# A graph message-passing layer: the edge stage written out with constant waits, the bias of p added by VectorE, one load of the source numbers, and two pairs of banks for the search rows

**Trace summary.** How to read it: one execution, slowest core, us unless ns; L and a number is a source line. 1 busy time by engine, 2 the same in 40 slices (tenths; PEclk the granted TensorE clock), 3 DMA queues, 4 the chain that set the end, 5 groups by cost and what they waited for, 6 DMA issues and landing times.

```text
span 1120.6 us, 19431 instructions
## 1 busy us (share of the span) xinstructions
PE 1025.6 (92%) x4817; PEld 509.6 (45%) x4817; DVE 614.9 (55%) x2137; ACT 850.2 (76%) x1379; POOL 758.9 (68%) x839
## 2 busy tenths in 40 slices
PE   7899694999999999999999999999999999999587
PEld 6777342444444444444444444444443444434365
DVE  7121666457544764467545754476444654446575
ACT  4322695788889888888888888988999999998122
POOL 6560077777777777777777777777777777777474
PEclk9766698999999999999999999999999999999699
DMA  7510144344333433344333433344334444334133
GB/s 280 177 46 0 39 126 127 94 128 129 114 110 106 134 118 106 101 134 125 106 104 122 125 117 109 106 136 125 99 108 129 136 120 120 103 123 128 48 99 103
DMA packets 73086, 127.69 MB, mean 114 GB/s; under 512 B 25105, under 2 KB 26130, under 8 KB 73058
## 3 DMA queue, kind: packets, MB, share of 16 engines
q1 hardware_dynamic: 47778, 75.98, 19.1%
q0 software_dynamic: 24992, 51.23, 17.8%
q10 hardware_dynamic: 288, 0.13, 0.1%
HBM read 63.11 MB, written 60.95 MB: 111 GB/s over the span
## 4 chain that ended last, share of the span: by engine, by line
PE 72%; DVE 8%; issue 6%; ACT 5%; POOL 4%; DMA 4%; DVEq 1%; SPq 0%; ACTq 0%; POOLq 0%
PE ps L1025 59%; ACT hots L557 4%; PE ps L980 3%; PE ps L978 3%; DVE ps L774 2%; DVE runm L784 2%; POOL gath L444 2%; PE ps L998 2%; POOL gath L410 2%; PE ps L1000 2%; DMA gath<-m_tab,last_i 2%; PE ps L965 1%; ACT pm L566 1%; PE ps L1011 1%; DMA gath<-q_tab,src_idx 1%
## 5 line engine op out<-in xcount | busy, mean ns | idle before, releaser
L410 POOL DMA_INDIRECT gath<-q_tab,src_idx x732 | 691.1, 944 | 313.7 <-issue 191.4
L557 ACT ACTIVATE hots<-src_b,hot_bias 128x512 fp8e4<-128x512 int32 x1225 | 769.0, 709 | 116.3 <-PE ps L1025 109.4
L1025 PE MATMUL ps<-hots,pieces 128*128 128x512 fp8e4 x3675 | 821.7, 380 | 28.3 <-ACT hots L557 20.3
L1025 PEld LDWEIGHTS ps<-hots,pieces 128*128 128x128 bf16 x3675 | 348.4, 98 | 472.0 <-issue 80.8
L784 DVE SCALAR_TENSOR_TENSOR runm<-runm,keep,ps 128x128 f32<-128x128 f32 x832 | 282.9, 340 | 23.3
L774 DVE SCALAR_TENSOR_TENSOR ps<-ps,w_sb,gath 128x128 f32<-128x128 f32 x732 | 241.5, 352 | 95.6 <-DMA gath<-q_tab,src_idx 87.6
L774 DVE SCALAR_TENSOR_TENSOR ps<-ww_b,w_sb,ps 128x128 f32<-128x128 f32 x100 | 32.8, 351 | 273.8 <-PE ps L1011 273.8
L444 POOL DMA_INDIRECT gath<-m_tab,last_i x49 | 46.9, 957 | 27.8 <-DMA m_tab<-runm 13.2
L998 PE MATMUL ps<-rise_hi,reached 128*128 128x416 bf16 x102 | 35.1, 344 | 31.0 <-DVE below L759 31.0
L759 DVE TENSOR_SCALAR_CACHE_REDUCE below<-ps,node_k 128x832 bf16<-128x832 f32 x51 | 55.0, 1079 | 0.0
L521 ACT COPY pm<-ps 128x896 f32<-128x896 f32 x7 | 6.3, 905 | 51.7 <-PE ps L980 51.7
(11 more groups left out here) (111 smaller groups left out, 426.7 us busy)
## 6 DMA issues: line engine op xcount, KB each, us to landing
m_tab<-runm SPq DMA_DIRECT2D x208, 256.0 KB, 2.1
gath<-q_tab,src_idx POOLq DMA_INDIRECT x732, 2.5
src_b<-in_src_pe_dram SPq DMA_DIRECT2D x25, 256.0 KB
xs<-in_x_dram SPq DMA_DIRECT2D x7, 448.0 KB, 8.8
hT<-runm SPq DMA_DIRECT2D x7, 448.0 KB, 2.8
q_tab<-gath SPq DMA_DIRECT2D x7, 448.0 KB, 2.5
out_dram<-xs SPq DMA_DIRECT2D x12, 256.0 KB, 2.1
src_idx<-in_src_dram SPq DMA_DIRECT2D x52, 8.0 KB
```

The costliest lines, as they stand in the source:

```text
L410: pool.indirect_dma_start(gath[:, s, j, :], None, q_tab, bass.IndirectOffsetOnAxis(src_idx[:, s // HALF, s % HALF * G + j:s % HALF * G + j ...
L557: nc.scalar.activation(hots[:, (k + 1 - slot) % 2, t % HALF_T, :], src_b[:, slot, :], ACT.Abs_reciprocal_sqrt, bias=hot_bias[:, t:t + 1], ...
L1025: last = nc.tensor.matmul(ps_acc[slot], pieces[:, k, t, :], hots[:, (step + 1 - slot) % 2, t % HALF_T, :], start=t == 0 and k == 0, stop=t ...
```

**Timings so far.**

| what | value |
|---|---|
| time, median of 3 runs (lowest to highest) | 1126.96 us (1124.24 to 1127.65) |
| profiled execution: its time, its span | 1122.77 us, 1120.6 us |
| mean granted TensorE clock | 0.948 |
| busy TensorE matmul | 1025.6 us (92%) |
| busy VectorE | 614.9 us (55%) |
| busy ScalarE | 850.2 us (76%) |
| busy GpSimd | 758.9 us (68%) |
| chain that ended last, by engine | PE 72%, DVE 8%, issue 6%, ACT 5%, POOL 4%, DMA 4% |
| one-hot products (L1025): first and last start | 129.3 and 1038.7 us |
| granted clock, 60 to 140 us; 140 to 200 us; 200 to 1020 us | 0.60; 0.89; 1.00 |

**Task.**

```python
# z = relu(layernorm(x)): 6250 nodes x 128; 106250 edges, sorted by edge_dst
Wd, Ws, ww = Wm[:H], Wm[H:2 * H], Wm[2 * H]
msgs = z[edge_dst] @ Wd + z[edge_src] @ Ws + edge_weight[:, None] * ww[None, :] + bm
agg = segment_max(msgs, edge_dst, num_segments=n)
agg = where(deg[:, None] > 0, agg, 0)
hidden = relu(z @ W1[:H] + agg @ W1[H:] + b1)
out = x + hidden @ W2 + b2
```

**Change tried.** The bias bm leaves the TensorE products of p; it is loaded to all partitions, and VectorE, no longer ScalarE, moves p out of PSUM and adds it. The source numbers come in one load instead of two per loop. The edge loops of TensorE, ScalarE and GpSimd are written out, without loop registers, and wait on constants; the one-hot buffers become a ring of 14 with one wait per tile in both directions instead of one per 7 tiles. Search rows alternate between two pairs of banks, so that a row waits for the count of the one two before; counting starts two loops later, and the masking of pm takes 10 tiles per loop instead of 7, over 5 loops. VectorE's message buffers go from 4 to 3 to make room in PSUM. The weights of the tail are loaded later, under a semaphore of their own.

```diff
 GE = G * P
-HALF_T = 7
-STEPS = NT // HALF_T
+RING = 14
 PIECES = 3
-TURN_AT = 4
+TURN_AT = 3
 ROW_AT = (8, 24, 40)
-MASKS = 7
-MASK_FROM = LOOPS - NT // MASKS
+COUNT_FROM = 3
+COUNT_TO = COUNT_FROM + COUNT_LOOPS
+MASKS = 10
+MASK_FROM = COUNT_TO + 1
 ONE = 2.0 ** -6
 STEEP = 2.0 ** 22
-MSGS = 4
+MSGS = 3
...
         pieces = sb("pieces", [P, PIECES, NT, D], BF16)
-        hots = sb("hots", [P, 2, HALF_T, GE], F8)
+        hots = sb("hots", [P, RING, GE], F8)
...
         b2_b = sb("b2_b", [P, D])
-        bm_row = sb("bm_row", [1, D])
+        bm_b = sb("bm_b", [P, D])
...
-        src_idx = sb("src_idx", [P, 2, PER_LOOP // 2], I32)
+        src_idx = sb("src_idx", [P, CH], I32)
...
         ps_qe = ps[:, 2, :].rearrange("p (j f) -> p j f", f=D)
-        ps_row = ps[:, 3:5, 0:HB]
-        ps_chunk = ps[:, 5, 0:NC]
-        ps_sel = ps[:, 5, 64:64 + NT]
-        ps_cmask = ps[:, 5, 128:128 + P]
-        ps_F = ps[:, 5, 256:256 + P]
-        ps_C = ps[:, 5, 384:384 + P]
-        ps_msg = ps[:, 6, :].rearrange("p (j f) -> p j f", f=D)
+        ps_row = [ps[:, 3 + 2 * i:5 + 2 * i, 0:HB] for i in range(2)]
+        ps_chunk = [ps[:, 3 + 2 * i, HB:HB + (NC + 1) // 2] for i in range(2)]
+        ps_sel = ps[:, 3, P:P + NT]
+        ps_cmask = ps[:, 3, 0:P]
+        ps_F = ps[:, 5, 0:P]
+        ps_C = ps[:, 6, 0:P]
+        ps_msg = ps[:, 7, D:4 * D].rearrange("p (j f) -> p j f", f=D)
         ps_ww = ps[:, 7, 0:D]
-        ps_b2 = ps[:, 7, D:2 * D]
+        ps_b2 = ps[:, 6, 0:D]
         ps_fix = [ps[:, i, :].rearrange("p (j f) -> p j f", f=D) for i in range(2)]
         ps_aggT = [ps[:, 2 + i, :] for i in range(2)]
...
-            def load_indices(i, half):
-                sp.dma_start(src_idx[:, half, :],
-                             src_pj[:, bass.ds(i * PER_LOOP + half * (PER_LOOP // 2), PER_LOOP // 2)]
-                             ).then_inc(src_idx_in[half], 16)
-            load_indices(0, 0)
-            load_indices(0, 1)
+            sp.dma_start(src_idx[:, :], src_pj).then_inc(src_in, 16)
             sp.dma_start(dst_sb[:, :], dst_pj).then_inc(edges_in, 16)
-            sp.dma_start(w_sb[:, :], ew.rearrange("(p j) -> p j", p=P)).then_inc(edges_in, 16)
...
                     keep_h(g + 1)
                 store_q(g)
-            with nc.allow_non_contiguous_dma(reason="one entry for each partition"):
-                sp.dma_start(b1_col[:, :], b1.rearrange("(f a) -> f a", a=1)).then_inc(weights_in, 16)
             sp.dma_start(wd[:, :], Wm[0:D, :]).then_inc(weights_in, 16)
-            sp.dma_start(bm_row[:, :], bm.rearrange("(a f) -> a f", a=1)).then_inc(weights_in, 16)
-            sp.dma_start(b2_b[:, :], b2.rearrange("(a f) -> a f", a=1).broadcast_to([P, D])).then_inc(weights_in, 16)
-            sp.dma_start(w1a[:, :], W1[0:D, :]).then_inc(weights_in, 16)
-            sp.dma_start(w1b[:, :], W1[D:2 * D, :]).then_inc(weights_in, 16)
-            sp.dma_start(w2[:, :], W2).then_inc(weights_in, 16)
+            sp.dma_start(bm_b[:, :], bm.rearrange("(a f) -> a f", a=1).broadcast_to([P, D])).then_inc(weights_in, 16)
...
-            def gather_group(i, s, last=False):
-                pool.wait_ge(src_idx_in[s // HALF], 16 * (i + 1))
-                pool.nop(nofuse=True)
+            pool.wait_ge(src_in, 16)
+            def gather_group(i, s):
                 for j in range(G):
+                    col = i * PER_LOOP + s * G + j
                     pool.indirect_dma_start(gath[:, s, j, :], None, q_tab,
-                                            bass.IndirectOffsetOnAxis(
-                                                src_idx[:, s // HALF, s % HALF * G + j:s % HALF * G + j + 1], 0)
-                                            ).then_inc(last_gathered[j] if last else gathered[s], 16)
-            for s in range(SLOTS):
-                gather_group(0, s)
-            def gather_loop(i, last):
+                                            bass.IndirectOffsetOnAxis(src_idx[:, col:col + 1], 0)
+                                            ).then_inc(last_gathered[j] if (i, s) == (LOOPS - 1, SLOTS - 1)
+                                                       else gathered[s], 16)
+            for i in range(LOOPS):
                 for s in range(SLOTS):
-                    if s == PS:
+                    if i and s == PS:
                         continue
-                    pool.wait_ge(edge_step, (i - 1) * (OPS * SLOTS) + OPS * (s + 1))
-                    pool.nop(nofuse=True)
-                    gather_group(i, s, last and s == SLOTS - 1)
-            with pool.Fori(1, LOOPS - 1) as i:
-                gather_loop(i, False)
-            gather_loop(LOOPS - 1, True)
+                    if i:
+                        pool.wait_ge(edge_step, (i - 1) * (OPS * SLOTS) + OPS * (s + 1))
+                    gather_group(i, s)
             for s in range(SLOTS):
...
-            def take_p(g):
-                act.wait_ge(p_made, g + 1)
-                nc.scalar.copy(pm[:, g * TG:(g + 1) * TG, :],
-                               ps_p[:, 0:TG * D].rearrange("p (t f) -> p t f", f=D)).then_inc(p_taken, 1)
             high_piece(0)
             high_piece(1)
             for g in range(NTG):
                 mid_piece(g)
-                take_p(g)
                 if g + 2 < NTG:
                     high_piece(g + 2)
...
-            def keep_columns(i, slot, first=False):
-                if first:
+            act.wait_ge(node_made, 2)
+            def keep_columns(i):
+                if i == 1:
                     act.wait_ge(edge_step, OPS * (PS + 1))
-                act.wait_ge(hot_used, i * STEPS)
-                nc.scalar.copy(gath[:, PS, :, :].rearrange("p j f -> p (j f)"), ps_acc[slot]).then_inc(qT_kept, 1)
-            def hot_group(i, h, slot, first=False, second=False, masks=False, last=False):
-                act.wait_ge(src_b_in[slot], 16 * (h + 1))
-                for k in range(STEPS):
-                    if k == 1 and not first:
-                        keep_columns(i - 1, 1 - slot, second)
-                    if not first or k >= 2:
-                        act.wait_ge(hot_used, (i - 1) * STEPS + k - 1)
-                        act.nop(nofuse=True)
-                    for t in range(k * HALF_T, (k + 1) * HALF_T):
-                        nc.scalar.activation(hots[:, (k + 1 - slot) % 2, t % HALF_T, :], src_b[:, slot, :],
-                                             ACT.Abs_reciprocal_sqrt, bias=hot_bias[:, t:t + 1], scale=STEEP,
-                                             saturate=False).then_inc(hot_made, 1)
-                if last:
-                    keep_columns(i, slot)
-                if masks:
-                    act.wait_ge(count_step, 3)
-                    for k in range(MASKS):
-                        tile = pm[:, bass.ds((i - MASK_FROM) * MASKS + k, 1), :].rearrange("p a f -> p (a f)")
-                        nc.scalar.activation(tile, tile, ACT.Identity,
-                                             scale=has[:, bass.ds((i - MASK_FROM) * MASKS + k, 1)]
-                                             ).then_inc(pm_masked, 1)
-            act.wait_ge(node_made, 2)
-            hot_group(1, 0, 1, first=True)
-            hot_group(2, 0, 0, second=True)
-            with act.Fori(1, LOOPS_B // 2) as h:
-                hot_group(2 * h + 1, h, 1)
-                hot_group(2 * h + 2, h, 0)
-            with act.Fori(LOOPS_B // 2, LOOPS // 2 - 1) as h:
-                hot_group(2 * h + 1, h, 1, masks=True)
-                hot_group(2 * h + 2, h, 0, masks=True)
-            hot_group(LOOPS - 1, LOOPS // 2 - 1, 1, masks=True, last=True)
+                act.wait_ge(hot_used, i * NT)
+                nc.scalar.copy(gath[:, PS, :, :].rearrange("p j f -> p (j f)"), ps_acc[i % 2]).then_inc(qT_kept, 1)
+            for i in range(1, LOOPS):
+                act.wait_ge(src_b_in[i % 2], 16 * ((i + 1) // 2))
+                for t in range(NT):
+                    n = (i - 1) * NT + t
+                    if t == RING - 1 and i > 1:
+                        keep_columns(i - 1)
+                    if n >= RING:
+                        act.wait_ge(hot_used, n - RING + 1)
+                    nc.scalar.activation(hots[:, n % RING, :], src_b[:, i % 2, :], ACT.Abs_reciprocal_sqrt,
+                                         bias=hot_bias[:, t:t + 1], scale=STEEP, saturate=False).then_inc(hot_made, 1)
+                if i == LOOPS - 1:
+                    keep_columns(i)
+                if i >= MASK_FROM:
+                    act.wait_ge(count_step, HAS_STEP)
+                    for t in range((i - MASK_FROM) * MASKS, min(NT, (i - MASK_FROM + 1) * MASKS)):
+                        nc.scalar.activation(pm[:, t, :], pm[:, t, :], ACT.Identity,
+                                             scale=has[:, t:t + 1]).then_inc(pm_masked, 1)
...
+            def take_p(g):
+                dve.wait_ge(p_made, g + 1)
+                nc.vector.tensor_tensor(pm[:, g * TG:(g + 1) * TG, :],
```

(176 more changed lines are left out.)

8 lines of the change are left out of this document (4 added, 4 removed).

**After the run.** New time over old: 0.9194, so faster.

| | before | after |
|---|---|---|
| median | 1125.89 us | 1035.04 us (1034.94 to 1035.69, 4 runs) |
| ratio of after to before | | 0.9194 (95% interval 0.9177 to 0.9211) |
| span of the profiled execution | 1120.6 us | 1033.1 us |
| first and last one-hot product | 129.3, 1038.7 us | 76.2, 936.6 us |
| first and last gather of q rows | 39.0, 1034.3 us | 38.3, 952.8 us |

The profiled span lost 87.5 us.

The account below looks back on a forecast made before the run. The prediction took TensorE's one-hot products and GpSimd's gathers, both starting after p, to bound the kernel. Both chains gave some 70 us, less about 8 us for waits and code: 62 us less, 1065 us, 8 times in 10 between 1042 and 1105.

Parts of the forecast that it names:

- The direction: Whole kernel: 62 us less; chance of faster 0.88, of no change 0.03, of slower 0.09.
- the two chains: Edge stage: TensorE's one-hot products and GpSimd's gathers both start when p is done; shortening both gives some 70 us.
- The bias products: p's stage on TensorE: 98 products, 33.9 us busy, go away; counted as 30 us, VectorE's added move being hidden.
- GpSimd's floor: Edge stage: first gather of loop 1 near 94 us, 700 gathers at 1.25 us, ending near 969 us.
- TensorE's edge stage: About 45 us less: nearly all of 31.0 us of count waits, some 14 of 20.3 us of one-hot waits.
- The allowance of 8 us for single waits and code: About 8 us taken off the gain for 1225 single waits each of TensorE and ScalarE, and fetching written-out code.
- The prediction's way to a slower kernel: Some 1000 added waits each break TensorE's pipeline for about 0.1 us, returning 100 us: 1155 us; chance of slower 0.09.

**Why the time fell by 91 us, and why 62 us were forecast.**

The main cause of the gain is the bias of p. TensorE made it as a product over one row for each tile; the stage in which p is made lasted 76.8 us with it, at a mean granted clock of 0.59, and the one-hot products and all of GpSimd's gathers but the first 32 stood behind it. With the bias added by VectorE instead, and nothing else of the change, the kernel went from 1124.86 to 1074.29 us, 50.6 of the 91 us, and GpSimd's pause after its first 32 gathers fell from 61.3 to 15.6 us. One load of the source numbers and GpSimd's loop written out, on top, took the rest of that pause away and gave 1060.70 us. The rest of the change, most of it on TensorE and ScalarE, gave 1035.04 us; these last 25.7 us were not taken apart further. The edge stage now ends when GpSimd's unbroken row of gathers does, 732 at 1.25 us each, 915 us in all.

- **The direction, and the two chains: right, but for one condition.** The prediction said that GpSimd and TensorE both run almost without a break through the edge stage, that both start when p is done, and that both must be shortened. With p and GpSimd's part changed alone the one-hot products still ran until 974.8 us and the kernel took 1060.70 us; with the index loads put back into the changed kernel it took 1047.78 us. That GpSimd's chain starts when p is done held for the kernel before only: its first 32 gathers run from 39.0 us on, and in the kernel after, where p's stage ends near 70 us, they go over into the others without a pause.
- **The bias products: too small a price, and this is the main miss.** The prediction counted 30 us, the share that the 98 bias products had in the busy time, as VectorE's added move of p would be hidden. The move was hidden but for one wait of TensorE of 2.6 us; the price was wrong. Alone the change to p brought 46.9 us to the first one-hot product (129.3 to 82.4 us) and 50.6 us to the time. The bias products also slowed what stood beside them: the granted clock was 0.50 in most of the stage, so the products of p and of q's copy ran at half speed too (14 products of the copy in about 3.2 us before, 1.7 us after; the median product of p 421 ns before, 275 ns after). The same 98 bias products made over 128 rows, instead of one, gave 1081.02 us, so 44 of the 51 us hung on the single row and not on the number of products. By an estimate from the spacing of the products at either clock, about 28 us were the low clock and 19 us the slower pace of the pairs. A row for this stood in the trace before: a granted clock of 0.60 from 60 to 140 us was shown, and the sum didn't use it.
- **GpSimd's floor: right in form, some 16 us too late, for the same reason.** The first gather of loop 1 was set at 94 us and the last at 969 us. As p's stage ended sooner still, VectorE had emptied the first slot (74.7 us) before the first 32 gathers were out, so there was no pause left: 78.5 us, and the last gather at 952.8 us. The 1.25 us per gather was exact.
- **TensorE's edge stage: near in number, in part by luck.** 45 us were forecast, all of them waits. From the first to the last one-hot product the stage went from 909.4 to 860.4 us, 49.0 us less, but only 35.9 of these are TensorE's idle time (48.8 to 12.9 us); 13.1 us are busy time (860.6 to 847.5 us), which the forecast did not contain. Waits for one-hots fell from 20.3 to 6.0 us, as forecast, and waits for counts from 31.0 to 6.4 us; but not all of that is due to the second pair of banks and the later counts, as they were down to 17.5 us with p and GpSimd's part changed alone. One wait of 13.9 us had followed from GpSimd's late start. The time doesn't get all that TensorE gained, as TensorE now ends ahead of the gathers: with 25 of them left out the kernel took 1014.70 us, and TensorE set the end. The second pair of banks is an instance: when each search row again waited for the count before it, the one-hot products took 872.1 us instead of 860.4, and the kernel took as long as with it (1034.98 us).
- **The allowance of 8 us for single waits and code: wrong in sign.** 48 products between two search rows took 10.79 us before and 10.52 us after, with a wait at each tile (first before, then after):

```profile
561.72 10.79 PE L1025 MATMUL ps<-hots,pieces 128*128 128x512 fp8e4 x48
```

```profile
507.90 10.52 PE L1021 MATMUL ps<-hots,pieces 128*128 128x512 fp8e4 x48
```

The busy time of all 3675 fell from 821.7 to 808.6 us (820.8 us with only p and GpSimd's part changed). The first loops of the kernel before were already written out, with waits on constants, and had 10.79 us as well (from 170.71 us on), so the gain isn't the writing out. What remains is that a wait stood before 7 tiles with an operation of its own, and now stands on the product. The weight loads of these products point that way, as their idle time put down to issue nearly vanished (first before, then after; 78.4 us with only p and GpSimd's part changed), but no run took this apart:

```profile
L1025 PEld LDWEIGHTS ps<-hots,pieces 128*128 128x128 bf16 x3675 | 348.4, 98 | 472.0 <-issue 80.8
```

```profile
L1021 PEld LDWEIGHTS ps<-hots,pieces 128*128 128x128 bf16 x3675 | 356.5, 98 | 428.4 <-issue 9.8
```

The prediction's way to a slower kernel, 0.1 us for each added wait, did not come about. (Its 1155 us is rounded: 1065 us without the allowance of 8, plus 100, is 1157 us.)

Of the 30 us between forecast and result, about 16 are the gathers' earlier end, which follows from the size of the bias step, and 8 the allowance; the rest is rounding and that the profiled execution of the kernel before took 1122.77 us, some 3 to 4 us less than its median.

The Trainium skill, page "TensorE: Matmul & The Clock Gate", section "What's actually happening", has two levels of the clock, and calls the lower one the default, which activity releases. The two levels agree with this trace (0.50 and 1.00). That products follow each other almost without a gap in the records did not bring the upper one here: 75.76 of 76.8 us were busy from 42.0 to 118.8 us, at 0.59, where 19.32 busy of 30 us after have 0.96. The Trainium skill, page "Trainium Kernel Development and Optimization", section "Performance Expectations", calls matmul busy time a bad metric for how close a kernel is to its peak, as matmuls are pipelined. The trace agrees: at the full clock TensorE's records leave no gap whether a tile of p and its bias takes 0.83 us, with one row, or 0.45 us, with 128.

**What to carry to other kernels.**

Where the profile shows a granted clock of half in a stage that looks fully busy, look for the instructions that go with it, and price them by the whole stage, their neighbours included, and not by their own share. A bias made as a product over one row was such a case here, and VectorE could add it while it moved the sums out of PSUM. When two engines run side by side at nearly the same pace, work out the floor of each from its own count and spacing (here 732 x 1.25 us), since the slower one takes over as soon as the other is shortened. Then look for pauses of the floor engine alone: here one index load that waited for a store cost 13 us.

**What the hardware showed that was not expected.**

- A float32 product over one row, alternating with one over 128 rows, made a tile (one product of each, two records apiece) take 0.83 us at full clock, where two products over 128 rows took 0.45 us; at half clock it was 1.45 against 0.85 us. The Trainium skill, page "TensorE: Matmul & The Clock Gate", section "LDWEIGHTS (loading the stationary operand)", has the weight load take the same time whatever the rows. For the load itself the trace agrees (182 ns with one row and 192 ns with 128, at full clock); the products stand 0.83 against 0.45 us apart all the same.
- The granted clock was 0.50 through most of p's stage with a one-row product beside each one over 128 rows, almost without a gap in the records (0.59 in the mean), and with 128 rows in both it was 0.83 in the first 10 us and 1.00 from then on.
- 1225 waits of TensorE on single tiles, satisfied in time, cost nothing that the spacing of its products shows: 10.52 us for 48 products with a wait at each of their 16 tiles, less than the 10.79 us with a wait for every 7 tiles.
